# Turning the key tiles of 42 of 64 chunks on the vector engine and through device memory instead of on the matmul engine, in one fused attention and FP4 feed-forward kernel

## The diff under test

For chunks 6 to 61 except the last one of each sequence (`SENT_K`, 42 chunks), the keys aren't turned on PE any more. DVE transposes them in 32x32 blocks into `probs` (`block_k`), one DMA stores the blocks in device memory (`k_away`, two buffers), and two sets of four DMAs fetch the early and the late half into `k_tok`, each once the product that reads the old half is done. In the odd steps DVE blocks the keys of the next chunk and, where it is sent too, of the one behind it, and the sends are issued there too. PE makes the product of the early keys right after the scores rather than within `attend`. The key tiles of a projection come first (`QK_ORDER`), the turn of x for the next unit moves to the end of the odd step, some work of DVE, ACT and POOL changes place, and the banks are given by tables, one for the first four chunks and one for the rest. The diff, cut where it only renames a bank's key or moves a line on ACT or POOL (`head_keys`, `turned_k` and `sent_k` hold the layouts and counts):

```diff
@@ -90,6 +90,7 @@
     SENT_HQ = range(1, END - 3)
...
     WARM = CHUNKS
+    SENT_K = [g for g in range(WARM + 2, END) if g % CHUNKS < CHUNKS - 1]
     LATE_HQ = range(1, END - 4, 2)
@@ -136,6 +137,7 @@
         qkT = sb("qkT", [P, 2 * PAIRS, HALF * P])
...
         k_tok = sb("k_tok", [P, INNER])
+        k_away = nc.dram_tensor("k_away", (2, P, INNER), F32, kind="Internal").ap()
         probs = sb("probs", [P, 1024 + PAIRS * VW])
@@ -213,6 +215,8 @@
             sem("h_square_ready"), sem("h_round"), sem("h_grid_ready"), sem("hq_ready"))
...
         attn_copied, hq_copied = sem("attn_copied"), sem("hq_copied")
+        k_blocks_ready, k_sent = sem("k_blocks_ready"), sem("k_sent")
+        early_k_back, late_k_back = sem("early_k_back"), sem("late_k_back")
         attn_blocks_ready, attn_sent, attn_back = (
@@ -224,7 +228,12 @@
...
+            if g < WARM:
+                return f"warm{g}"
             return g % CHUNKS if g < END else g - END + CHUNKS
+
+        def unit_place(u, t):
+            return place(HALF * (u - 1) + t) if u else "first"
@@ -246,22 +255,11 @@
                 (step if g < WARM or not even_step else odd_step if g % 2 else even_step)(*divmod(g, CHUNKS))
...
-        keys = []
-        for c in range(CHUNKS):
-            odd, update = c % 2 == 1, c < CHUNKS - 1
-
-            keys += [("none", "c", c)] * (c == 2) + [("late_kv", c, n) for n in range(2) if c]
-            keys += [("x", c, 0)] * (not odd) + [("scores", c, n) for n in range(2 if update else 4)]
-            keys += [("k", c, n) for n in range(2) if update] + [("xq", c, 0)]
-            keys += [("v", c, n) for n in range(2)] + [("kv", c, n) for n in range(2) if update]
-            keys += [("av", c, n) for n in range(4)] + [("wo", (c - 1) % CHUNKS, 0)]
-            keys += [("qk", c, n) for n in range(4) if odd] + [("down", (c - 1) % CHUNKS, 0)] * odd
-            keys += [("gate_up", c, n) for n in range(4)]
-            keys += [("qk", c, n) for n in range(4, PAIRS) if odd] + [("down", c, 0)] * odd
-
-
-        QK_ORDER = [0, 4, 2, 6, 1, 5, 3, 7]
+        QK_ORDER = [4, 5, 6, 7, 0, 2, 1, 3]
         FIRST_QK_ORDER = [0, 2, 4, 6, 1, 3, 5, 7]
+
+        def first_pairs_ready(u):
+            return PAIRS * u + (6 if u else 4)
@@ -271,13 +269,34 @@
...
-        spread = []
-        for key in keys:
-            if key[0] in ("av", "kv", "late_kv") and key[2] % 2 == 0 and len(spread) % 8 == 7:
-                spread.append(("none", len(spread), 0))
-            spread.append(key)
-        spread += [("none", len(spread) + k, 0) for k in range(-len(spread) % 8)]
-
+        warm = {
+            "x": [(0,), (), (4,), ()],
+            "scores": [(1, 2), (5, 6), (5, 6), (2, 3, 4, 5)],
+            "k": [(3, 4), (7, 0), (7, 0), ()],
+            "xq": [(5,), (1,), (1,), (6,)],
+            "v": [(6, 7), (2, 3), (2, 3), (7, 0)],
+            "kv": [(0, 1), (4, 5), (4, 5), ()],
+            "av": [(2, 3, 4, 5), (6, 7, 0, 1), (6, 7, 0, 1), (1, 2, 3, 4)],
+            "wo": [(2,), (2,), (5,), (6,)],
+            "gate_up": [(7, 0, 1, 2), (0, 1, 2, 3), (3, 4, 5, 6), (3, 4, 5, 6)],
+            "late_kv": [(), (3, 4), (2, 3), (0, 1)],
+            "qk": [(), (3, 4, 5, 6, 4, 5, 6, 7), (), (6, 7, 0, 1, 7, 0, 1, 2)],
+            "down": [(7,), (0,), (2,), (3,)],
+        }
+        steady = {
+            "x": [(4,), (), (0,), ()],
+            "scores": [(3, 0), (4, 3), (2, 7), (7, 1, 4, 3)],
+            "kv": [(5, 6), (6, 7), (5, 6), ()],
+            "xq": [(7,), (0,), (1,), (0,)],
+            "v": [(2, 1), (2, 0), (0, 2), (0, 5)],
+            "av": [(5, 6, 3, 4), (6, 7, 4, 5), (3, 4, 6, 7), (1, 2, 6, 7)],
+            "gate_up": [(7, 6, 2, 5), (6, 3, 0, 4), (1, 3, 0, 2), (5, 7, 3, 0)],
+            "late_kv": [(), (0, 1), (3, 4), (5, 6)],
+            "qk": [(), (1, 3, 1, 7, 2, 7, 6, 5), (), (4, 3, 4, 1, 6, 2, 5, 7)],
+            "wo": [(2,), (5,), (5,), (0,)],
+            "down": [(5,), (1,), (2,), (1,)],
+            "k": [(4, 5), (0, 5), (0, 1), ()],
+        }
@@ -294,9 +313,13 @@
         }
...
                      for k, places in enumerate(steps) for n, at in enumerate(places)}
-        bank_of = {**in_turn(first, 8), **in_turn(spread, 8), **end_banks}
-        bank_of.update({(name, c, n): bank_of["av", c, n] for name in ("attn", "hq") for c in range(CHUNKS)
-                        for n in range(2)})
+        steady_banks = {(name, c, n): at for name, steps in steady.items()
+                        for c, places in enumerate(steps) for n, at in enumerate(places)}
+        warm_banks = {(name, f"warm{g}", n): at for name, steps in warm.items()
+                      for g, places in enumerate(steps) for n, at in enumerate(places)}
+        bank_of = {**in_turn(first, 8), **warm_banks, **steady_banks, **end_banks}
+        bank_of.update({(name, f"warm{g}", n): bank_of["av", f"warm{g}", n] for name in ("attn", "hq")
+                        for g in range(WARM) for n in range(2)})
...
@@ -439,6 +462,20 @@
         def down_step(n):
...
+        def sent_k(n):
+            return sum(g < n for g in SENT_K)
+
+        def turned_k(n):
+            return sum(g % CHUNKS < CHUNKS - 1 for g in range(n)) - sent_k(n)
+
+        k_blocks = probs[:, 0:INNER].rearrange("p (a h c j) -> p h j a c", a=GROUPS, h=2, c=GROUP)
+        k_by_pair = k_tok[:].rearrange("p (h f j) -> p h j f", h=2, j=HALF_PAIRS)
+
+        def head_keys(n, rows, pair, odd):
+            if n in SENT_K:
+                return k_by_pair[rows, pair // HALF_PAIRS, pair % HALF_PAIRS, DH * odd:DH * odd + DH]
+            return k_tok[rows, pair * P + DH * odd:pair * P + DH * odd + DH]
+
         attn_raw = attn[:].rearrange("p (i k c) -> p i k c", i=GROUPS, c=GROUP)
@@ -547,6 +584,32 @@
                     sp.dma_start(attn[GROUP * a:GROUP * (a + 1), :].rearrange("r (i e) -> r i e", i=GROUPS), at[a]
...
+            def send_k(n):
+                sp.wait_ge(k_blocks_ready, sent_k(n) + 1)
+                if sent_k(n) > 1:
+                    sp.wait_ge(early_k_back, 16 * GROUPS * (sent_k(n) - 1))
+                    sp.wait_ge(late_k_back, 16 * GROUPS * (sent_k(n) - 1))
+                sp.dma_start(k_away[sent_k(n) % 2], probs[:, 0:INNER]).then_inc(k_sent, 16)
+
+            def fetch_k(n, late, back):
+                at = k_away[sent_k(n) % 2].rearrange("(i r) (a h e) -> a h r i e", r=GROUP, a=GROUPS, h=2)
+                to = k_tok[:].rearrange("p (h i e) -> p h i e", h=2, i=GROUPS)
+                for a in range(GROUPS):
+                    h = int((a >= GROUPS // 2) != late)
+                    sp.dma_start(to[GROUP * a:GROUP * (a + 1), h], at[a, h]).then_inc(back, 16)
+
+            def fetch_early_k(n):
+                b, c = divmod(n, CHUNKS)
+                sp.wait_ge(k_sent, 16 * (sent_k(n) + 1))
+                sp.wait_ge(kv_early_done, (CHUNKS - 1) * b + c)
+                fetch_k(n, False, early_k_back)
+
+            def fetch_late_k(n):
+                b, c = divmod(n, CHUNKS)
+                sp.wait_ge(k_sent, 16 * (sent_k(n) + 1))
+                sp.wait_ge(kv_done, (CHUNKS - 1) * b + c)
+                fetch_k(n, True, late_k_back)
+
             def store(n):
@@ -558,6 +621,10 @@
                 if c % 2 == 0:
...
                         store(g - 4)
+                    if g in SENT_K:
+                        fetch_late_k(g)
+                    if g + 1 in SENT_K:
+                        fetch_early_k(g + 1)
                     if g in SENT_ATTN:
@@ -565,12 +632,21 @@
                         send_hq(g - 3)
...
                 else:
+                    if g in SENT_K:
+                        fetch_late_k(g)
                     if g - 3 in SENT_HQ:
                         send_hq(g - 3)
+                    if g in SENT_ATTN:
+                        send_attn(g)
+                    if g - 3 in SENT_HQ:
                         fetch_hq(g - 3)
                     if g in SENT_ATTN:
-                        send_attn(g)
                         fetch_attn(g)
+                    if g + 1 in SENT_K:
+                        send_k(g + 1)
+                        fetch_early_k(g + 1)
+                    if g + 2 in SENT_K:
+                        send_k(g + 2)
                     if exists(g - 4, END - 4):
...
@@ -660,7 +736,7 @@
...
                 t = c % 2
-                pe.wait_ge(qk_ready, PAIRS * u + 4)
+                pe.wait_ge(qk_ready, first_pairs_ready(u))
                 to = [banks.take(pe, ("scores", place(g), odd), b, probs_ready,
@@ -681,7 +757,7 @@
                 t = c % 2
...
-                    pe.wait_ge(qk_ready, PAIRS * u + 4 * (n + 1))
+                    pe.wait_ge(qk_ready, PAIRS * (u + 1) if n else first_pairs_ready(u))
                     to = [banks.take(pe, ("scores", place(g), 2 * n + odd), b, probs_ready,
@@ -708,21 +784,21 @@
             def turn_k(b, c, g):
...
                 for n in range(2):
```

(110 more changed lines are left out.)

## What the kernel has to compute

```python
def attention(x, Wq, Wk, Wv, Wo, bo):               # x is layernormed; 16 heads of 64
    q = relu(split_heads(x @ Wq)) + 1e-3
    k = relu(split_heads(x @ Wk)) + 1e-3
    v = split_heads(x @ Wv)
    context = cumsum(einsum('bhnd,bhne->bhnde', k, v), axis=2)   # causal, linear attention
    D_inv = 1 / einsum('bhnd,bhnd->bhn', cumsum(k, axis=2), q)
    return merge_heads(einsum('bhnd,bhnde,bhn->bhne', q, context, D_inv)) @ Wo + bo

def ffn(x, w_gate, w_up, w_down):                   # hidden size 704
    # fp4_linear rounds both operands to blocks of 16 FP4 values, then multiplies
    h = silu(fp4_linear(x, w_gate)) * fp4_linear(x, w_up)
    return fp4_linear(h, w_down)

x = x + attention(layernorm(x), ...)
x = x + ffn(layernorm(x), ...)
```

## The kernel as it stood

| | before |
|---|---|
| median of 3 executions | 1554.55 us (1552.29 to 1557.08) |
| profiled execution | 1555.95 us, its span 1553.7 us |
| PE busy | 1500.2 us (97%) |
| PEld (weight loads) busy | 1400.9 us (90%) |
| DVE busy | 1131.7 us (73%) |
| POOL busy | 727.4 us (47%) |
| ACT busy | 644.2 us (41%) |
| DMA queue q1 | 159120 packets, 129.75 MB, 28.2% of 16 engines |

### One profiled run, no edit

One profiled execution on the slowest core, in us unless ns is written; L12 is line 12 of the kernel. 1 busy time (PEld: TensorE's weight loads), 2 busy tenths in 40 slices (PEclk: granted clock), 3 DMA queues, 4 the chain that ended last, 5 costly groups with the idle time before them and its releaser, 6 DMA issues.

```text
span 1553.7 us, 55070 instructions
## 1 busy us (share of the span) xinstructions
PE 1500.2 (97%) x23652; PEld 1400.9 (90%) x23652; DVE 1131.7 (73%) x2322; ACT 644.2 (41%) x1165; POOL 727.4 (47%) x822
## 2 busy tenths in 40 slices
PE   8989999999999999999999999999999999999998
PEld 7888899889989999999889989899999999989998
DVE  8787676867777777676767777767767777767767
ACT  6433344344443344444344443444443343442433
POOL 4322454443554444554443555444554544554543
PEclk9999999999999999999999999999999999999999
DMA  4102233233233223233233233233233232232210
GB/s 165 33 2 58 71 97 110 79 88 98 82 97 107 87 83 101 79 97 110 75 93 93 86 98 101 78 98 93 77 107 93 80 103 84 83 110 85 75 58 16
DMA packets 159360, 133.25 MB, mean 86 GB/s; under 512 B 12944, under 2 KB 150672, under 8 KB 159120
## 3 DMA queue, kind: packets, MB, share of 16 engines
q1 hardware_dynamic: 159120, 129.75, 28.2%
HBM read 68.09 MB, written 61.60 MB: 83 GB/s over the span
## 4 chain that ended last, share of the span: by engine, by line
issue 23%; PE 18%; DVE 17%; POOL 15%; DMA 13%; SPq 7%; ACT 3%; DVEq 0%; POOLq 0%; ACTq 0%
PE bank L591 12%; DMA attn<-attn_away 4%; DMA hq_away<-hq_blocks 4%; DMA attn_away<-probs 4%; POOL attnT_lo L1499 4%; DVE attn L1861 3%; DVE hq_blocks L1930 3%; SPq L530 3%; POOL hqT_lo L1511 3%; POOL x_bias L1460 2%; POOL xq L1538 2%; POOL hq L1487 2%; SPq L547 2%; ACT attnT_hi L1185 1%; PE bank L795 1%
## 5 line engine op out<-in xcount | busy, mean ns | idle before, releaser
L591 PE MATMUL bank<-xT_hi,wqk_hi 128*128 128x256 f32 x1024 | 211.3, 288 | 1.3 <-DVE hqT_lo L1679 1.3
L591 PE MATMUL bank<-xT_hi,wqk_lo 128*128 128x256 f32 x1024 | 203.7, 280 | 0.0
L591 PE MATMUL bank<-xT_lo,wqk_hi 128*128 128x256 f32 x1024 | 203.6, 280 | 0.0
L1538 POOL TENSOR_TENSOR xq<-x_scaled,x_scale 128x256 f32<-128x256 f32 x64 | 57.9, 904 | 310.6 <-DVE x_scaled L1726 310.6
L1112 ACT ACTIVATE qkT<-bank 128x512 f32<-128x512 f32 x256 | 148.5, 592 | 122.7 <-PE bank L591 120.4
L1499 POOL TENSOR_TENSOR attnT_lo<-attn,attnT_hi 128x1024 fp32r<-128x1024 f32 x58 | 156.9, 2705 | 62.3 <-ACT attnT_hi L1185 62.3
L1559 POOL TENSOR_SCALAR qkT<-qkT 128x512 f32<-128x512 f32 x256 | 158.4, 631 | 34.3 <-ACT qkT L1112 33.2
L591 PEld LDWEIGHTS bank<-xT_hi,wqk_hi 128*128 128x128 f32 x1024 | 157.2, 188 | 5.1 <-issue 1.9
L591 PEld LDWEIGHTS bank<-xT_hi,wqk_lo 128*128 128x128 f32 x1024 | 156.7, 188 | 0.0
L591 PEld LDWEIGHTS bank<-xT_lo,wqk_hi 128*128 128x128 f32 x1024 | 156.6, 188 | 0.0
L1235 ACT ACTIVATE silu<-bank 128x352 f32<-128x352 f32 x128 | 58.4, 457 | 229.2 <-PE bank L591 229.2
(11 more groups left out here) (219 smaller groups left out, 3869.9 us busy)
## 6 DMA issues: line engine op xcount, KB each, us to landing
attn<-attn_away SPq DMA_DIRECT2D x232, 128.0 KB, 2.9
hq_away<-hq_blocks SPq DMA_DIRECT2D x58, 384.0 KB, 3.2
hq<-hq_away SPq DMA_DIRECT2D x232, 96.0 KB, 2.2
attn_away<-probs SPq DMA_DIRECT2D x58, 256.0 KB, 2.7
attn_away<-probs SPq DMA_DIRECT2D x116, 128.0 KB, 2.7
x_in<-in_L_attn_x SPq DMA_DIRECT2D x32, 256.0 KB, 2.9
out<-out_sb SPq DMA_DIRECT2D x64, 128.0 KB, 2.6
qkT<-in_L_attn_Wq SPq DMA_DIRECT2D x1, 1024.0 KB, 7.5
```

Source lines behind the costliest of these rows:

```text
L591: at = pe.matmul(dst, lhs_at(kt), rhs_at(kt), start=first and kt == 0, stop=last and kt == k_tiles - 1)
L1538: pool.tensor_tensor(blocks(xq[:], XB), blocks(x_scaled[:], XB), each(x_scale[:], XB), ALU.mult).then_inc(xq_ready, 1)
```

## On the chip

Change in run time: -0.42%.

The kernel after takes 1546.66 us against 1553.01 us for the kernel before in the same comparison: a ratio of 0.9958, 95% interval 0.9941 to 0.9975. It is faster by 0.4%, where 2.7% was forecast. The profiled execution took 1543.53 us, with a span of 1541.8 us.

A forecast was written before the change was run, and what follows sets the result against it. The prediction took PE to bound the steady stretch, busy for 1318.6 of 1350 us. From 1554.5 us it took 45.8 us of key turns and added 4 us of net new waits: 1513 us, range 1498 to 1542 us.

The forecast's parts named there:

- 45.8 us of key turns: On PE, 336 of 384 key transposes removed, eight in each of 42 chunks, 0.136 us each: worth 45.8 us.
- 4 us of new waits: PE's new waits, taken net of state waits that may shrink a little: 4 us added to the time.
- the moved product costs PE nothing by count: On PE, the moved early product and the order of the projection were said to cost nothing by count.
- PE's busy time as the time: In the steady stretch, what leaves PE's stream leaves the time, as long as nothing new makes PE wait.
- the keys' way from transpose to product: Through memory: 1.2 us of DVE, 2.7 send, about 2.9 fetch, some 8 us with issues; PE should seldom wait.
- the strongest way to the other side: DVE's extra transposes in 28 odd steps delay the next masks; 2 us of PE lost in each, 56 in all: 1565 us.
- 42 transposes of keys at 1.22 us each: On DVE, 42 block transposes of 1024 columns, priced by the attention output's: 51 us more, about 76% busy in steady stretch.

## Afterwards

### Why the prediction was wrong

The forecast was 1513 us: 45.8 us of key turns taken off a PE that bounds the kernel, and 4 us of new waits against them. Measured: 1546.66 us, 0.4% faster than before.

**The main cause is a weight load with a step of 16 bytes.** PE did lose its 336 key turns (52.4 to 6.6 us of busy time). But the new layout puts the columns of one head four floats apart, and PE loads them as the stationary operand of keys by values. Each load takes 213 ns instead of 135, and the product's busy time grew from 65.3 to 107.5 us. PE's total stayed at 1498.7 us, against 1500.2. Two kernels show that it is the step. The kernel before with this layout alone, and no key sent, took 1586.57 us, 1.93% more, with the same 213 ns; and the kernel after, with the loads reading neighbouring floats (of the wrong features), had 39.0 us less of PE and took 1527.63 us, which by the ratios to the kernel before, 0.9818 and 0.9958, is about 22 us less than with the step. A step of two floats cost nothing (1558.11 us, a ratio of 1.0005 to the kernel before, loads at 135 ns). The prediction's step that failed is its sentence that the moved product costs PE nothing by count: the count was right, and the price of one changed with the operand's layout, which the diff showed.

The Trainium skill, in Advanced Engine Details and Errata, section Memory Cachelines, gives SBUF 16-byte lines and says that a line needs at least two hits to hide the memory's latency. The runs agree: with two columns in 16 bytes the load took 135 ns, with one 213 ns.

**What leaves PE does not leave the time one for one.** The prediction took PE's busy time as the time, but for 4 us. Adding 46.9 us to the product in the kernel before cost 30 us, and PE's idle time fell from 53.5 to 40.4 us. Taking 39.0 us of PE away from the kernel after gave about 22 us, and PE's idle time rose from 43.1 to 63.4 us. So in these two kernels about 0.6 of a change in PE's work showed in the time, both ways. That PE at 97% is near balance with DVE and the transfers is an explanation that fits this and is not shown by itself. The profiles have a sign of it in the chain of work that ended last, followed back from the last instruction, in shares of the span. PE's work is only 18% of it in the kernel before, though PE is busy for 97% of the span, and 77% in the kernel after:

```profile
issue 23%; PE 18%; DVE 17%; POOL 15%; DMA 13%; SPq 7%; ACT 3%; DVEq 0%; POOLq 0%; ACTq 0%
```
```profile
PE 77%; DVE 7%; issue 3%; DMA 3%; POOL 2%; SPq 1%; ACT 1%; DVEq 0%; POOLq 0%; ACTq 0%
```

The share is a sign and no measure, since the exchange was about the same in both. So the forecast would have been optimistic even with cheap loads: 1527.63 us, not 1513. In the profiles of the kernel before and of the one with cheap loads, PE's busy time fell by 40.5 us and not by 45.8, and its idle time rose by 9.9 us and not by 4.

**The new waits.** In the kernel after they were no loss: PE idled 43.1 us in all, 10.4 less than before. 14.9 us of waits for the state of linear attention were gone, and 9.1 us ahead of the keys were new. With the cheap loads the wait for the keys was 24.0 us. The prediction put the keys' way from transpose to product at some 8 us, of 1.2 us on DVE, 2.7 for the send, 2.9 for the fetch and the issues. The medians in the kernel after were 2.07, 3.6 and 2.1 us: DVE and the send were put too low, since the send was priced by one of half its size, and the fetch too high. In the longest wait with the cheap loads the way took 11.4 us, with a fetch that landed after 4.4 us instead of 2.0. Fetching the keys from elsewhere, without waiting for the send, removed this wait (0.1 us) but left PE's idle time at 67.2 us: it moved to DVE's copy of the early product of a sequence's first chunk, 27.2 us, behind masks that wait 23.3 us for key blocks to leave their buffer. The prediction had named this delay of the masks as the strongest way to the other side: 2 us of PE in each of 28 odd steps, 56 us in all, and a time of 1565 us. The delay is real (in the kernel after the masks waited 15.4 us for key blocks, in 14 steps), but it costs a part of the gain and not all of it. Which share of the 63.4 us of idle time with cheap loads is the send's, the fetch's and DVE's own stays open.

**DVE's transposes were mis-sized.** The prediction priced 42 transposes of keys at 1.22 us each, 51 us, by those of the attention output, which write neighbouring floats. The keys' write every fourth float and took 2.07 us, 86.7 us in all. With plain writes they took 1.24 us. This wasn't the cause of the miss: with plain writes on top of the cheap loads the time, 1524.41 us beside 1527.63, can't be told apart.

### What to carry to other kernels

When data comes by a new way, cost the reader too: look at the access pattern with which the next operation reads it, above all a stationary operand, and take its price from a row with the same pattern, not only the same count. For PE's loads an interleave of two floats was free here, and one of four gave back 42.2 of the 45.8 us that the change had taken off PE; whether block transposes and transfers can give the layout with two was not tried. Where an engine is busy for 97% of the time, test the exchange rate with one run that adds known work to it, before work taken off it is counted in full.

### What was not expected of the hardware

**Writes with a step of four floats are slow on two more engines.** DVE's 32x32 block transpose of 128x1024 floats took 2.07 us when it wrote every fourth float and 1.24 us when it wrote neighbouring ones. ACT's copy of 128x512 floats out of PSUM took 1125 ns with a step of four, 627 with a step of two and 590 with none.

**A busy share can grow without work.** DVE's busy time grew by 161 us in the kernel after, of which the key transposes are 86.7. Most of the rest are two operations on 256 columns, whose means went from about 435 to about 900 ns. The timeline of the kernel after shows what stretches them:

```profile
619.64 0.42 DVE L1812 SCALAR_TENSOR_TENSOR x_scaled<-x_square,x_scaled 128x256 f32<-128x256 bf16 x1
619.67 2.63 POOL L1587 TENSOR_TENSOR attnT_lo<-attn,attnT_hi 128x1024 fp32r<-128x1024 f32 x1 [7.45 <-ACT attnT_hi L1269]
...
620.10 2.49 DVE L1814 SCALAR_TENSOR_TENSOR x_scaled<-x_square,x_scaled 128x256 f32<-128x256 bf16 x1
```

The operation behind the start of GpSimd's 2.63 us took 2.49 us instead of 0.42 and ended 0.3 us behind it. It is no single case: of the 128 such operations of the kernel after 28 took 2.49 to 2.62 us, and each of the 28 started within this GpSimd operation and ended 0.3 us behind it; in the kernel before none took longer than 1.24 us and none started there. In the kernel before DVE was waiting, not working, through 64.3 us of that same GpSimd operation, so the growth of its busy share from 73% to 84% isn't all work:

```profile
DVE inv_den L1859 <- POOL attnT_lo L1499: 64.3, 28, 2.3
```

The Trainium skill, in GPSIMD Engine Reference, section Architecture, says that GpSimd's SBUF port is shared with the vector engine. The traces fit that, 2.49 us beside 0.42; no run here tests it by itself.
